# Splitting the experts' inner values into 16-bit halves before they are turned, not after

### What does this kernel compute?

```python
# first mixture, per expert e; ws1, ws2, ws3 are the shared expert
def _ffn(t, a, b, c):
    return jax.nn.silu(t @ a.T) * (t @ c.T) @ b.T
for e in range(E):
    y = y + cw[:, e:e + 1] * _ffn(xf, w1[e], w2[e], w3[e])
y = y + _ffn(xf, ws1, ws2, ws3)
# second mixture
h = jax.nn.silu(jnp.einsum('td,edf->etf', tokens, w1))
y = jnp.einsum('etf,efd->etd', h, w2)
out = jnp.einsum('te,etd->td', gates, y)
```

### What was edited?

After the gate (or the activation, in the second mixture) ACT copies the inner values into 16-bit high halves in SBUF (`split_hi`) and DVE writes the low halves (`split_lo`). PE then turns both with a 16-bit identity, into two banks of PSUM as 16-bit values. ACT copies the turned high halves out (`hidden_hi`), and DVE the turned low halves (`hidden_lo`), which was a subtraction before and waited for `hidden_hi`. The new stages stand behind `silu` on ACT and behind `gate` on DVE. `silu` and `gate` now wait for `split_lo` of two blocks before where they waited for `turn`. The buffers of the halves share SBUF with the router's tables.

```diff
@@ -818,7 +818,7 @@
 
 
 
-    ident, tri, ones16 = idents
+    ident, ident16, tri, ones16 = idents
     ne = E + shared
     nm = hid // P
     nw = 2 * hid if gated else hid
@@ -836,9 +836,13 @@
         w = sb("w", [P, ne, COLS], F16)
         wst = [room[:, u * (2 * nw + n2):(u + 1) * (2 * nw + n2)] for u in range(2)]
         rst, rh, rl = sb("rst", [P, 2, E]), sb("rh", [P, 2, E], F16), sb("rl", [P, 2, E], F16)
-        lg, pr, sel1, sel2, tmp = (sb(n, [P, NT, E]) for n in ("lg", "pr", "sel1", "sel2", "tmp"))
+        TE = NT * E
+        shift_room = sb("shift_room", [P, max(9 * TE, 2 * hid)])
+        lg, pr, sel1, sel2, tmp = (shift_room[:, i * TE:(i + 1) * TE].rearrange("p (t e) -> p t e", e=E) for i in range(5))
+        rank, tot, incl, ones = (shift_room[:, i * TE:(i + 1) * TE].rearrange("p (e t) -> p e t", e=E) for i in range(5, 9))
+        halves16 = shift_room[:, 0:2 * hid].bitcast(F16).rearrange("p (s u k) -> p s u k", s=2, u=2)
+        ghs, gls = halves16[:, 0], halves16[:, 1]
         both = sb("both", [P, E, NT], F16)
-        rank, tot, incl, ones = (sb(n, [P, E, NT]) for n in ("rank", "tot", "incl", "ones"))
         consts = sb("consts", [P, E + NT + NB])
         cnt, nblk, iblk, start = (sb(n, [P, E]) for n in ("cnt", "nblk", "iblk", "start"))
         m, m1, m2, rd = (sb(n, [P, NT]) for n in ("m", "m1", "m2", "rd"))
@@ -864,6 +868,7 @@
 
         h_done, g_done, t_done, y_done = (sem(n) for n in ("h_done", "g_done", "t_done", "y_done"))
         xl_done, gl_done, y_out = (sem(n) for n in ("xl_done", "gl_done", "y_out"))
+        s_hi, s_lo = sem("s_hi"), sem("s_lo")
         xt_done, xh_done, silu_done, gh_done = (sem(n) for n in ("xt_done", "xh_done", "silu_done", "gh_done"))
         x_in, y_sent = ([sem(f"{n}{u}") for u in range(R)] for n in ("x_in", "y_sent"))
 
@@ -881,7 +886,8 @@
             prepare(w[:].rearrange("p e c -> p (e c)")[:, 0:2 * NT * 2 * P], {"sync": first_loads})
         ph = [[pst(f"ph{u}{k}", [P, 512]) for k in range(2)] for u in range(2)]
         px = pst("px", [P, 512])
-        pt = pst("pt", [P, nm * P])
+        pt = pst("pt", [P, 2, 512])
+        turned = pt[:].rearrange("p s n -> p (s n)").bitcast(F16).rearrange("p (s n) -> p s n", s=2)[:, :, 0:nm * P].rearrange("p s (m q) -> p s m q", m=nm)
         py = pst("py", [P, 512])
         block = ctx.enter_context(nc.Block())
 
@@ -944,6 +950,7 @@
 
         @block.scalar
         def _(act):
+            act.sem_inc(gh_done, 1)
             act.wait_ge(r_in, 16)
             nc.scalar.activation(rh[:], rst[:], ACT.Copy, scale=WS).then_inc(r_hi, 1)
 
@@ -978,7 +985,7 @@
                         act.wait_ge(g_done, base + n + 1)
                         nc.scalar.activation(act_out[v][:], ph[v][0][:, 0:hid], ACT.Silu, scale=1.0 / WS).then_inc(silu_done, 1)
                     else:
-                        act.wait_ge(t_done, base + n + 1)
+                        act.wait_ge(s_lo, base + n + 1)
                         nc.scalar.activation(g[v][:, 0:wcol], ph[v][0][:, 0:wcol], ACT.Silu, scale=1.0 / WS)
                         nc.scalar.activation(g[v][:, wcol:], ph[v][1][:, 0:wcol], ACT.Silu, scale=1.0 / WS).then_inc(g_done, 1)
                 return silu
@@ -987,21 +994,29 @@
                 def hidden_hi(n, u, q):
                     act.wait_ge(t_done, base + n + 1 + AHEAD)
                     act.wait_ge(y_done, base + n + 1)
-                    nc.scalar.activation(gh[:, u % 2], pt[:].rearrange("p (m q) -> p m q", m=nm), ACT.Copy).then_inc(gh_done, 1)
+                    nc.scalar.activation(gh[:, u % 2], turned[:, 0], ACT.Copy).then_inc(gh_done, 1)
                 return hidden_hi
 
+            def split_hi_of(base):
+                def split_hi(n, u, q):
+                    act.wait_ge(g_done, base + n + 1 + AHEAD)
+                    act.wait_ge(t_done, base + n + 1)
+                    nc.scalar.activation(ghs[:, u % 2], g[u % 2][:], ACT.Copy).then_inc(s_hi, 1)
+                return split_hi
+
             if shared:
-                pipelined(act, NS, 4, (2, silu_of(0)), (1, hidden_hi_of(0)), (0, more_weights))
+                pipelined(act, NS, 4, (2, silu_of(0)), (2, split_hi_of(0)), (1, hidden_hi_of(0)), (0, more_weights))
             def spare_turn(n, u, q):
                 if later is not None and type(n) is int and NB - 7 <= n < NB - 2:
                     later["scalar"](act, spare, n - NB + 7)
 
-            pipelined(act, NB, R, (3, rows_hi), (2, silu_of(NS)), (1, hidden_hi_of(NS)), (0, spare_turn))
+            pipelined(act, NB, R, (3, rows_hi), (2, silu_of(NS)), (2, split_hi_of(NS)), (1, hidden_hi_of(NS)), (0, spare_turn))
 
         @block.vector
         def _(dve):
             ch = Chain(dve, link)
             dve.sem_inc(g_done, AHEAD)
+            dve.sem_inc(s_lo, AHEAD)
             for one in (y_out, gl_done, xl_done):
                 dve.sem_inc(one, 1)
             dve.wait_ge(r_hi, 1)
@@ -1092,15 +1107,23 @@
                     v = u % 2
                     if gated:
                         dve.wait_ge(silu_done, base + n + 1)
-                        dve.wait_ge(t_done, base + n + 1)
+                        dve.wait_ge(s_lo, base + n + 1)
                         nc.vector.scalar_tensor_tensor(g[v][:], ph[v][1][:, 0:hid], 1.0 / WS, act_out[v][:], ALU.mult, ALU.mult).then_inc(g_done, 1)
                 return gate
 
             def hidden_lo_of(base):
                 def hidden_lo(n, u, q):
-                    dve.wait_ge(gh_done, base + n + 1)
-                    TT(gl[:, u % 2], pt[:].rearrange("p (m q) -> p m q", m=nm), gh[:, u % 2], ALU.subtract).then_inc(gl_done, 1)
+                    dve.wait_ge(t_done, base + n + 1 + AHEAD)
+                    dve.wait_ge(y_done, base + n + 1)
+                    nc.vector.tensor_copy(gl[:, u % 2], turned[:, 1]).then_inc(gl_done, 1)
                 return hidden_lo
+
+            def split_lo_of(base):
+                def split_lo(n, u, q):
+                    dve.wait_ge(s_hi, base + n + 1)
+                    dve.wait_ge(t_done, base + n + 1)
+                    TT(gls[:, u % 2], g[u % 2][:], ghs[:, u % 2], ALU.subtract).then_inc(s_lo, 1)
+                return split_lo
 
             def add_shared(n, u, q):
                 dve.wait_ge(y_done, n + 1 + AHEAD)
@@ -1112,12 +1135,12 @@
                 nc.vector.tensor_scalar(ys[u][:], py[:, 0:D], xb[u][:, ROW + DB - 2:ROW + DB - 1], None, ALU.mult).then_inc(y_out, 1)
 
             if shared:
-                pipelined(dve, NS, 4, (2, gate_of(0)), (1, hidden_lo_of(0)), (0, add_shared), (0, more_weights))
+                pipelined(dve, NS, 4, (2, gate_of(0)), (2, split_lo_of(0)), (1, hidden_lo_of(0)), (0, add_shared), (0, more_weights))
             def spare_turn(n, u, q):
                 if later is not None and type(n) is int and NB - 7 <= n < NB - 2:
                     later["vector"](dve, spare, n - NB + 7)
 
-            pipelined(dve, NB, R, (3, rows_lo), (2, gate_of(NS)), (1, hidden_lo_of(NS)), (0, share), (0, spare_turn))
+            pipelined(dve, NB, R, (3, rows_lo), (2, gate_of(NS)), (2, split_lo_of(NS)), (1, hidden_lo_of(NS)), (0, share), (0, spare_turn))
             for c, part in enumerate(parts):
                 dve.wait_ge(sums_in[c], 16)
                 if c == 0 and regroup is not None:
@@ -1160,6 +1183,7 @@
                     v = u % 2
                     e = expert(n)
                     pe.wait_ge(gl_done, base + n + 2)
+                    pe.wait_ge(gh_done, base + n + 2)
                     pe.wait_ge(y_out, base + n + 1)
                     for j, (a, o) in enumerate(((gh, O_2H), (gl, O_2H), (gh, O_2L))):
                         for k in range(nm):
@@ -1171,10 +1195,12 @@
             def turn_of(base):
                 def turn(n, u, q):
                     v = u % 2
-                    pe.wait_ge(g_done, base + n + 1 + AHEAD)
+                    pe.wait_ge(s_lo, base + n + 1 + AHEAD)
                     pe.wait_ge(gl_done, base + n + 1)
-                    for k in range(nm):
-                        ins = nc.tensor.transpose(pt[:, k * P:(k + 1) * P], g[v][:, k * P:(k + 1) * P], ident[:])
+                    pe.wait_ge(gh_done, base + n + 1)
+                    for i, s in enumerate((ghs, gls)):
+                        for k in range(nm):
+                            ins = nc.tensor.transpose(turned[:, i, k, :], s[:, v, k * P:(k + 1) * P], ident16[:])
                     ins.then_inc(t_done, 1)
                 return turn
 
@@ -1753,7 +1779,7 @@
         sums = nc.dram_tensor("sums", [2 * T + RING * P, D], F32, kind="Internal").ap()
         xx = stack.enter_context(nc.sbuf_tensor("xx", [P, 2, 2, NT, P], F16))
         xh, xl = xx[:, 0], xx[:, 1]
-        idents = ident, tri, ones16
+        idents = ident, ident16, tri, ones16
         hx = nc.dram_tensor("hx", [T, D], F32, kind="Internal").ap()
 
         patch_embedding(nc, dr, h, xx, (ident, ident16, tri, ones16), fill)
```

### What does the profiler show before the change?

The page is one execution under the profiler, slowest core; times in us unless marked ns, Lnnn a source line. Parts: engine busy times, 40 slices in busy tenths (PEclk is TensorE's granted clock), DMA queues, the critical chain, the costliest instruction groups (busy, mean ns, idle before and its releaser), DMA issues. The chain is left out here.

```text
span 1294.4 us, 25358 instructions
## 1 busy us (share of the span) xinstructions
PE 908.9 (70%) x8625; PEld 649.9 (50%) x8626; DVE 808.4 (62%) x1398; ACT 569.0 (44%) x1030; POOL 476.1 (37%) x486
## 2 busy tenths in 40 slices
PE   6875639348878999814687788778861009999980
PEld 6872225225546666513355555556751006777760
DVE  6967869776744544665189888887863533333335
ACT  2462210335523333415477777774454214444430
POOL 0133100327102222336465656663783661222221
PEclk9995559669989999956599988986895559999995
DMA  8405000215562222144000000000003541211114
GB/s 238 138 17 147 12 1 0 91 61 186 202 211 62 57 57 60 45 135 110 1 2 2 2 2 2 2 2 2 2 1 129 199 137 38 55 52 54 54 41 167
DMA packets 61641, 89.85 MB, mean 69 GB/s; under 512 B 19037, under 2 KB 53313, under 8 KB 59129
## 3 DMA queue, kind: packets, MB, share of 16 engines
q1 hardware_dynamic: 53696, 73.11, 19.2%
q0 software_dynamic: 7584, 15.62, 3.4%
q10 hardware_dynamic: 281, 0.04, 0.0%
HBM read 60.65 MB, written 27.69 MB: 68 GB/s over the span
## 5 line engine op out<-in xcount | busy, mean ns | idle before, releaser
L940 POOL DMA_INDIRECT sums<-f_ys,f_xb x86 | 84.9, 987 | 336.1 <-DVE f_ys L1112 336.1
L1102 DVE TENSOR_TENSOR f_gl<-f_pt,f_gh 128x512 f16<-128x512 f32 (+1 forms) x104 | 82.8, 796 | 118.1 <-ACT f_gh L990 118.1
L1166 PE MATMUL f_py<-f_w,f_gh 128*128 (+1 forms) x1004 | 118.9, 247 | 6.7 <-DVE h L1107 4.7
L934 POOL DMA_INDIRECT slots<-f_xr,f_pos x72 | 78.1, 1085 | 63.2 <-DVEq L1074 41.8
L1096 DVE SCALAR_TENSOR_TENSOR f_g<-f_ph,f_act 128x512 f32<-128x512 f32 x61 | 42.1, 690 | 92.3 <-ACT f_act L979 92.2
L1166 PEld LDWEIGHTS f_py<-f_w,f_gh 128*128 128x128 f16 x1004 | 88.2, 98 | 10.2 <-DVE f_gl L1102 4.9
L979 ACT ACTIVATE f_act<-f_ph 128x512 f32<-128x512 f32 x61 | 36.4, 597 | 120.3 <-PE f_ph L88 119.9
L1698 POOL TENSOR_TENSOR at_qsl<-at_qs,at_qsh 128x864 f16<-128x864 f32 x32 | 58.4, 1823 | 81.5 <-ACT at_qsh L1528 64.2
L1177 PE MATMUL f_pt<-ident,f_g 128*128 128x128 f32 x502 | 72.1, 273 | 12.1 <-DVE f_gl L1102 12.1
L990 ACT ACTIVATE f_gh<-f_pt 128x512 f16<-128x512 f32 (+1 forms) x104 | 71.3, 686 | 13.2 <-PE f_pt L1177 13.2
L1177 PEld LDWEIGHTS f_pt<-ident,f_g 128*128 128x128 f32 x502 | 60.5, 141 | 29.9 <-DVE f_g L1096 14.2
(11 more groups left out here) (390 smaller groups left out, 2852.2 us busy)
## 6 DMA issues: line engine op xcount, KB each, us to landing
room<-in_f_w SPq DMA_DIRECT2D x9, 1408.0 KB, 7.1
room<-in_f_w SPq DMA_DIRECT2D x8, 1344.0 KB, 7.2
pp_x<-in_x SPq DMA_DIRECT2D x18, 480.0 KB, 3.6
f_xb<-slots SPq DMA_DIRECT2D x86, 96.0 KB, 1.9
slots<-fill SPq DMA_DIRECT2D x10, 679.0 KB, 11.3
f_xr<-sums SPq DMA_DIRECT2D x4, 1152.0 KB, 7.0
pp_wl<-in_tok_w SPq DMA_DIRECT2D x5, 720.0 KB, 14.8
f_xb<-slots SPq DMA_DIRECT2D x86, 33.0 KB, 1.9
```

The lines of the kernel that those rows point to most:

```text
L934: nc.gpsimd.indirect_dma_start(out=slots, out_offset=bass.IndirectOffsetOnAxis(ap=pos[:, a, t:t + 1], axis=0), in_=xr[:, a, t, :], in_offs ...
L940: nc.gpsimd.indirect_dma_start(out=sums, out_offset=bass.IndirectOffsetOnAxis(ap=xb[u][:, ROW + DB - 1:ROW + DB].bitcast(I32), axis=0), in ...
L1102: TT(gl[:, u % 2], pt[:].rearrange("p (m q) -> p m q", m=nm), gh[:, u % 2], ALU.subtract).then_inc(gl_done, 1)
L1166: ins = nc.tensor.matmul(py[:, 0:D], a[:, v, k, :], w[:, e, o + k * D:o + (k + 1) * D], start=(j == 0 and k == 0), stop=(j == 2 and k == n ...
```

### How long did it take before?

| what | before |
|---|---|
| median time of 3 runs | 1290.15 us (1288.43 to 1294.51) |
| time of the profiled execution | 1296.38 us |
| its span | 1294.4 us |
| mean granted PE clock, share of full | 0.833 |
| busy, share of span: PE, DVE, ACT, POOL | 70%, 62%, 44%, 37% |
| shared expert's blocks, from the first to the last output | 293.0 to 366.7 us |
| sorted blocks of the first mixture, one block | 4.06 us (from 482.33 to 486.39) |
| sorted blocks of the second mixture, one block | 4.18 us (from 1122.95 to 1127.13) |
| four 32-bit transposes (L1177), first start to the start of the next matmul | 0.43 us |
| mean of `hidden_hi` (L990) and `hidden_lo` (L1102), both mixtures | 686 ns, 796 ns |
| ACT's weight copies (L953, L954) | 1.90 and 0.83 us |
| DVE's weight splits (L1015, L1016, L1017) | 1.23, 1.24 and 0.98 us |
| longest wait of `hidden_lo` for `hidden_hi` in the shared blocks | 0.58 us, once in two blocks |

### What was expected?

PE was taken to bound the sorted blocks, a ScalarE-VectorE ring the shared ones. Adding 16 us (ring), 4 (attention's weight pieces) and 2 (filling and draining) gave 1290 + 22 = 1312 us; predicted 1311, 1298 to 1324, slower by over 0.5%: 0.83.

### Did it help?

Run time went up by 3.0%.

| | before | after |
|---|---|---|
| median time | 1290.15 us | 1328.75 us (1328.58 to 1330.38, 3 runs) |
| ratio, 95% interval | | 1.030 (1.028 to 1.032), slower |
| profiled execution, its span | 1296.38, 1294.4 us | 1328.58, 1326.8 us |
| mean granted PE clock | 0.833 | 0.838 |

A forecast was written before the change was run, and what follows sets the result against it.

The forecast's parts named there:

- PE's work stays the same: In PE's turn: twice as many squares, but 16-bit at 0.053 us each against 0.108 for 32-bit, so PE's work stays.
- The shared blocks' ring: Shared expert's blocks: ScalarE-VectorE ring from one weight copy to the next, 8.79 to 10.8 us; 8 weight sets, 16 us.
- The sorted blocks keep their time, as both passes fit beneath PE: Sorted blocks, PE bound at 4.06 us each: ScalarE and VectorE each get one 0.6 us pass, without added time.
- The way to a faster kernel: Low-half subtraction no longer waits for the high copy: 0.58 us per weight set, 8 given back, 1285 us; over 0.5% faster: 0.06.
- Five blocks with pieces of attention's weights, 0.8 us each: Five sorted blocks near 527 to 545 us carry pieces of attention's weights: 0.8 us more each, 4 us.
- Filling and draining, 2 us: Longer filling and draining of three pipelines adds 2 us.

### Why was the prediction wrong?

The prediction was slower, 1311 us, 1298 to 1324; the measured time is 1328.75. The way was right and the size too small. The main cause of the outcome is latency, not work. The change puts two more passes, one behind the other on two engines, between the first product and the turn, and other engines wait for them. In the shared blocks the ring between ScalarE and VectorE grows by them (14.0 us of the 32.4 that the traces differ by); in the sorted blocks of the first mixture (13.5 us), and less in the second mixture (4.3 us), PE's sequencer, the part that reads its instructions, is held ahead of the transposes. Work has a smaller part: the kernel before with as many passes that nobody waits for took 1300.12 us, about 8 to 10 us more, of which 4.7 in the shared blocks.

- **PE's work stays the same: held.** 8 short transposes took the place of 4 long ones, and PE's busy time went from 908.9 to 915.9 us. With half of the new transposes left out the kernel took 1327.67 us, and a block no less.
- **The shared blocks' ring: held, slightly over-sized.** The chain from one of ScalarE's weight copies through VectorE and back to the next was forecast to go from 8.8 to 10.8 us, 16 us in all, because `split_hi` waits for a gate behind VectorE's weight splits and ScalarE's copy queues behind it. The ring measured 10.5, and the stretch grew by 14.0 us. (The seven passes at 0.6 us in it are 4.2 us and not the 4.3 of the forecast, which matters little.) With these blocks done as before and all else changed, the kernel took 1315.26 us.
- **The sorted blocks keep their time, as both passes fit beneath PE: this step failed.** It was read from busy time: PE 19.80 of 20 us, ScalarE 7.3, VectorE 10.2. What it left out is the path through all three engines. PE's sequencer paced PE at almost its own speed (3.82 us for a block at the quickest) and came to the wait ahead of the transposes only 0.36 us after VectorE's last result. The change made the path from the first matmul over activation, gate, split, split and copy 5.4 us long, where it was 4.3. With the 3.1 us from there to the next first matmul but one that is 8.5 us for two blocks, 4.25 each without the turn of the loop. The wait ahead of the transposes went from 0.05 to 0.48 us (median), and a block from 3.97 (mean of 24; the 4.06 of the forecast is a single one) to 4.32 us. Nothing else in a block grew: from this wait to the sequencer's next instruction it was 0.13 us before and 0.48 after, in the mean.
- **The way to a faster kernel: didn't open.** The low half no longer waits for the high copy, but the low split waits for the high split instead, 0.70 us in each sorted block of the first mixture.
- **What showed it.** With the copies of the turned halves moved ahead of the splits, all work unchanged, that wait went back to 0.05 us and a block to 4.15 us (the kernel to 1316.65 us; of the 12.4 us between the traces 9.3 lie in the first mixture with its shared blocks, and 4.7 where the edit changes nothing). The other half of the loss stayed, and there the sequencer went on 0.06 to 0.08 us after the low split had ended in 39 of 48 blocks of two traces, one with 8 transposes a block and one with 4: the path is one copy shorter, 8.1 us for two blocks, and still longer than before. With as many passes of the same length that no engine waits for, a sorted block took 4.06 us, and none of its 0.09 us lay at the wait ahead of the transposes.
- **Five blocks with pieces of attention's weights, 0.8 us each: too much for that reason.** The last eight sorted outputs took 3.3 us more than before, of which 8 blocks at the general 0.35 us are 2.8; about 0.5 us is left for the pieces.
- **Filling and draining, 2 us: about right.** From the last shared output to the first sorted one it took 2.2 us more, the end 0.8.
- **The second mixture.** It was forecast to stay and lost 4.3 us. A block took 4.31 us before and 4.41 changed, and 0.08 of these 0.10 us lie at the same wait of the sequencer (0.13 us to its next instruction before, 0.21 changed). With both copies first a block took 4.42 us, with VectorE's copy alone first 4.36. With both first the sequencer went on 0.10 to 0.13 us behind the low split, in 28 of 40 blocks. That the split alone holds it in the changed kernel isn't shown, as there the step follows the copy.

In a sum: 14.0 in place of 16, 13.5 in place of 4, 4.3 in place of 0, 3 in place of 2, and 2.4 less in the stretches ahead of the first gate and between the mixtures, together 32.4 us. The rest up to the medians' 38.6 us is that the traced execution before took 6.2 us more than its median.

### What carries over to other kernels?

A busy share near 100% says what an engine does, and not how much later its input may come. Before passes are put into a software pipeline, walk the ring once, from an engine's instruction through all that it feeds back to the wait that holds its stream, and compare its length with the period times the number of blocks in flight; then ask how long the stream had been past that wait. Idle engines next door don't make a serial pass free. Where a new stage of a later block is put on an engine, its place in the order decides what it delays: a copy that frees a buffer for the next engine goes ahead of a pass that starts the next block.

### What did the runs show of the hardware?

- PE's sequencer can be the pace while matmuls look 99% busy: between two waits ahead of `first` it needed 3.82 us at the quickest. The expert's number is loaded twice in a block, about 0.30 us each (296 ns at least, 302 in the median, a quarter of them 0.36 to 0.53 us) and 0.15 us for the arithmetic behind it, and each dynamic address took a step of about 0.125 us.
- A wait attached to a weight load held the sequencer's later instructions too: its next instruction came 0.06 to 0.08 us after the awaited subtraction in 39 of 48 blocks and never before its end, while PE started the weight load itself 0.94 us after that end (median). The Trainium skill, Perfetto Trace Analysis, section Tensor Engine Instruction, has the instruction pushed to a wait queue and the sequencer free for the next one. The measurement doesn't show that freedom here; whether the queue was full, or holds only so many, no run tells.
- DVE's copy of 512 16-bit values from PSUM took 0.42 us where the subtraction of 32-bit ones took 0.68. ACT's copy of 512 values from PSUM took 0.58 us from 16 bit and 0.59 from 32 bit.
- Two 16-bit transposes in place of each 32-bit one left PE's time for a turn as it was, 0.45 us for 8 against 0.44 for 4 at full clock, in the sorted blocks.
